# Layer 0 of a two-layer pixel block: sign change of the means on GpSimd, and a new order on ScalarE, TensorE and VectorE

## Chip, core and metric

One core of a Trainium2 chip runs the whole program in one launch. The metric is the device time of that launch in microseconds, the median of several runs. The core has five instruction queues: TensorE (PE in the profile, with PEld for its weight loads), VectorE (DVE), ScalarE (ACT), GpSimd (POOL) and SyncE (SP), which here only issues DMAs. Each runs its instructions in the order in which they are written and meets the others at semaphores.

## What is computed

The input has four images of 128 channels and 128x128 pixels. Each layer adds to x a function of its group-normalised self, pixel by pixel over the channels. Layer 0 calls its block twice, on the image and on its transpose; as the block works on pixels alone, both results are equal and the kernel takes one of them doubled.

```python
def _ln(x, g, b):
    mu = jnp.mean(x, axis=-1, keepdims=True)
    var = jnp.mean(jnp.square(x - mu), axis=-1, keepdims=True)
    return (x - mu) * jax.lax.rsqrt(var + EPS) * g + b
...
t = _ln(t, ln0_g, ln0_b)
y1 = _ln(t, ln1_g, ln1_b)
t = t + jnp.einsum('btc,oc->bto', jax.nn.sigmoid(y1) * y1, W_out)
wht = jnp.einsum('btc,oc->bto', _ln(t, ln2_g, ln2_b), W_whiten)
k = jnp.square(jax.nn.relu(jnp.einsum('btc,hc->bth', wht, W_key)))
r = jax.nn.sigmoid(jnp.einsum('btc,oc->bto', wht, W_recep))
t = t + r * jnp.einsum('bth,ch->btc', k, W_value)
...
# layer 1, per pixel, on group-normalised x
ek = jnp.exp(k); eB = jnp.exp(B)
out = q * (jnp.einsum('ji,bit->bjt', eB, ek * v) / jnp.einsum('ji,bit->bjt', eB, ek))
x = x + jnp.einsum('oj,bjt->bot', Wm, out)
```

## The kernel before

Two images lie in SBUF at a time, channels on the 128 partitions. Layer 0 goes through each in 32 tiles of 512 pixels. A tile is turned so that pixels lie on partitions, in four pieces of 128 columns, because the three normalisations are over channels: a mean and a variance are then one number per partition and piece, so 128x4 for a tile.

The work of a tile is spread over five steps. Step g works on tile g-1 (first norm), g-2 (second norm, sigmoid product, out projection), g-3 (third norm), g-4 (keys, squares, the gate r) and g-5 (last sum), called n1 to n5 in the code. Each engine has its own `step(g)`, and the order of lines in it is the order of its queue; nothing else sets it. There are 128 + 5 steps. After each image's tiles `layer_1` runs 16 pairs of tiles. In steps 8 to 29 of the first three images VectorE also takes the statistics of the next image's 32 blocks (`next_stats`, gn_in, L774), one or two a step.

The way of a tile: ScalarE scales it (gx, L530); TensorE turns it into bank 0; VectorE takes statistics (halves[0], L739), aggregates them (moment[0], L750) and centres (L799); ScalarE scales by rstd[0] (u, L517); GpSimd adds the bias (t0, L623). VectorE takes the statistics of t0 (halves[1]) and a step later moment[1]. From moment[i], for i = 1 and 2, VectorE makes minus_mean[i], the mean times -1 (L755); GpSimd raises the variance to the power -0.5 (rstd[i], L601) and multiplies the two (shift[i], L604); ScalarE then applies both (normed[i], L491). TensorE turns normed[1] back (back1), ScalarE takes silu of it (s, L522), TensorE multiplies by the out weights (w), VectorE adds (t1, named t in the profile, L827), and t1 goes through the third norm likewise into bank 7. ScalarE copies that rounded (z_hi, L535), VectorE keeps the rest (z_lo, `low`, L762); `keys` and the gate r are products of three passes each (L331 to L333); relu (L503), square on GpSimd (L592), `values` on TensorE (L342), tanh of r (th, L540), and VectorE's L805, L809 and L812 put the result into xs.

The lines that the change is about, on VectorE in `moments` and on GpSimd in `rsqrt`:

```python
v.tensor_scalar(minus_mean[i][:, :], moment[i][:, 0::2], -1.0, None, ALU.mult)  # VectorE
...
wait(pool, moment_ready[i] if i == 0 else minus_ready[i], n + 1)                  # GpSimd
tt(rstd[i][:, :], var, minus_half[:, :], ALU.pow)
tt(shift[i][:, :], minus_mean[i][:, :], rstd[i][:, :], ALU.mult)
```

Of the kernel before, what the change touches and what calls it, by code (L numbers as in the profile page):

```python
# [67 lines left out]
def piece(i):  # L68
    return slice(i * C, (i + 1) * C)


def preact_kernel(nc, x, consts, vecs, rows, w_whiten, w_key_t, w_recep_t, w_value_t, w_out_t,
                  w_qkv_t, b_t, w_m_t, out):
    with ExitStack() as ctx:
# [198 lines left out]
        def _(pe):  # L273
# [71 lines left out]
            def step(g):  # L345

                n1, n2, n3, n4, n5 = (g - i for i in range(1, 6))
                behind = behind_layer_1(g)
                pairs_done = (g // TILES) * PAIRS
                if not behind:  # L350
                    values(n5, 1)
                    values(n5, 2)
                if on(g, 1):
                    if behind:
                        pe.wait_ge(ys_ready, pairs_done * 2)
                    wait(pe, gx_ready, n1 + 1)
                    wait(pe, u_ready, n1)
                    transpose_pieces(bank[0], gx).then_inc(pix_done, 1)
                if not behind:
                    keys(n4, 0)  # L360
                    keys(n4, 1)
                values(n5, 3)
                if on(g, 2):
                    wait(pe, silu_ready, n2)
                    for part in (1, 2):
                        if norm_at(g, part):
                            small_free(*norm_at(g, part), part)
                    wait(pe, normed_ready[1], n2 + 1)
                    transpose_pieces(bank[1], normed[1]).then_inc(back_done[1], 1)
                if on(g, 3):  # L370
                    wait(pe, tanh_ready, n5 + 1)
                    wait(pe, t1_ready, n3 + 1)
                    transpose_pieces(bank[6], t1).then_inc(tback_done, 1)
                keys(n4, 2)
                keys(n4, 3)
                if on(g, 4):
                    wait(pe, acc_ready, n3 + 1)
                    product(bank[6][:, :], piece(HJ)).then_inc(r_done, 1)
                if on(g, 2):
                    wait(pe, t1_ready, n2)  # L380
                    wait(pe, silu_ready, n2 + 1)
                    for i in range(PIECES):
                        last = one(bank[2][:, piece(i)], s[:, piece(i)], two_out_t[:, :])
                    last.then_inc(w_done, 1)
                for part in (1, 2):
                    if norm_at(g, part - 1):
                        group_norm(*norm_at(g, part - 1), part)
                if not starts_layer_1(g):
                    values(n4, 0)
                if on(g, 3):  # L390
                    wait(pe, z_lo_ready, n3)
                    wait(pe, normed_ready[2], n3 + 1)
                    transpose_pieces(bank[7], normed[2]).then_inc(back_done[2], 1)
# [82 lines left out]
        def _(act):  # L476
# [29 lines left out]
            def step(g):  # L506

                n1, n2, n3, n4 = (g - i for i in range(1, 5))
                norm(1, n2)
                relu(n4, 0)  # L510
                relu(n4, 1)
                if on(g, 1):
                    wait(act, t0_ready, n1)
                    wait(act, centred, n1 + 1)
                    wait(act, rstd_ready[0], n1 + 1)
                    for q in range(PIECES):
                        last = f(u0[:, piece(q)], bank[0][:, piece(q)], ACT.Copy, scale=rstd[0][:, q:q + 1])  # L517
                    last.then_inc(u_ready, 1)
                if on(g, 2):
                    wait(act, w_done, n2)  # L520
                    wait(act, back_done[1], n2 + 1)
                    f(s[:, :], bank[1][:, :], ACT.Silu, bias=b1, scale=g1).then_inc(silu_ready, 1)  # L522
                norm(2, n3)
                relu(n4, 2)
                if on(g, 0):
                    b, t = divmod(g, TILES)
                    if t == 0:
                        act.wait_ge(gn_dve, (norms_before(b, 0) + 1) * GN_DVE)
                    wait(act, pix_done, g)
                    f(gx[:, :], tile_at(g), ACT.Identity, bias=shift_in[b % 2][:, :],  # L530
                      scale=gain_in[b % 2][:, :]).then_inc(gx_ready, 1)
                if on(g, 3):
                    wait(act, r_done, n3)
                    wait(act, back_done[2], n3 + 1)
                    f(z_hi[:, :], bank[7][:, :], ACT.Copy).then_inc(z_hi_ready, 1)  # L535
                relu(n4, 3)
                if on(g, 4):
                    wait(act, ff_ready, n4)
                    wait(act, r_done, n4 + 1)
                    f(th[:, :], bank[6][:, :], ACT.Tanh, bias=half_bias_r[:, :], scale=0.5).then_inc(tanh_ready, 1)  # L540
# [31 lines left out]
        def _(pool):  # L572
# [21 lines left out]
            def rsqrt(i, n):  # L594

                if 0 <= n < ALL:
                    if i == 1:
                        wait(pool, normed_ready[1], n)
                    wait(pool, moment_ready[i] if i == 0 else minus_ready[i], n + 1)
                    var = moment[i][:, 1::2]  # L600
                    tt(rstd[i][:, :], var, minus_half[:, :], ALU.pow).then_inc(rstd_ready[i], 1)  # L601
                    if i:
                        wait(pool, rstd_ready[i], n + 1)
                        tt(shift[i][:, :], minus_mean[i][:, :], rstd[i][:, :], ALU.mult).then_inc(shift_ready[i], 1)  # L604

# [47 lines left out]
        def _(dve):  # L653
# [88 lines left out]
            def moments(i, n):  # L742

                if not 0 <= n < ALL:
                    return
                wait(dve, halves_ready[i], n + 1)
                if i == 1:
                    wait(dve, rstd_ready[1], n)
                for q in range(PIECES):
                    last = v.bn_aggr(moment[i][:, 2 * q:2 * q + 2], halves[i][:, q * STAT:(q + 1) * STAT])  # L750
                last.then_inc(moment_ready[i], 1)
                if i:
                    wait(dve, shift_ready[i], n)
                    wait(dve, moment_ready[i], n + 1)
                    v.tensor_scalar(minus_mean[i][:, :], moment[i][:, 0::2], -1.0, None, ALU.mult)\  # L755
                     .then_inc(minus_ready[i], 1)

            def low(n):

# [16 lines left out]
            def step(g):  # L776
# [4 lines left out]
                for part in range(3):  # L781
                    if norm_at(g, part):
                        group_norm(*norm_at(g, part), part)
                moments(1, n2)
                if on(g, 3):
                    wait(dve, t1_ready, n3 + 1)
                    halves_of(2, n3, t1)
                if not behind_layer_1(g):
                    low(n4)
                moments(2, n3)  # L790
                if on(g, 1):
                    wait(dve, pix_done, n1 + 1)
# [98 lines left out]
```

## Time and profile before

| | |
|---|---|
| median of 3 runs | 1762.05 us (1760.88 to 1762.69) |
| the profiled execution | 1757.87 us, span 1755.7 us |
| granted TensorE clock, mean | 0.987 |
| TensorE busy | 1630.3 us (93%) |
| VectorE busy | 1585.6 us (90%) |
| ScalarE busy | 1417.9 us (81%) |
| GpSimd busy | 1358.9 us (77%) |
| minus_mean on VectorE, L755 | 256 rows, 129.4 us |
| rstd on GpSimd, L601 | 384 rows, 387.9 us |
| squares on GpSimd, L592 | 512 rows, 532.4 us |
| chain that ended last | VectorE 64%, ScalarE 18%, TensorE 10%, issue 6% |

The median is 4.2 us above the profiled execution, whose rows are used throughout. A row of the time line has the start, the duration, the engine, the line, the operation, what it writes and reads, how many instructions it stands for, and in brackets the idle time before it with what ended it. Rows of one engine overlap a little, by 0.04 us on GpSimd and by 0.1 us or so on VectorE and ScalarE, so the pace of an engine is read from starts and not from durations. TensorE's ends are modelled, and its rows touch each other even where it waits.

### The profile page before, as it was taken

Reading aid. Unit: us, or ns where it says so; the run is one execution under the profiler, and the core shown is the slowest. Engines: PE = TensorE matmul, PEld = TensorE weight load, DVE = VectorE, ACT = ScalarE, POOL = GpSimd, SP = SyncE. Lnnn points to the kernel's source line nnn. Section 1 sums busy time; section 2 is a strip of 40 time slices with the busy share of each in tenths; the row PEclk is TensorE's granted clock in tenths of the full one; section 3 lists DMA queues with packets and bytes.
Section 4 is the critical chain, followed back from the end, with each engine's and each line's share of the span. In section 5 each row is a group of like instructions: output and inputs, shape, how many; then the busy total and the mean of one; then the engine's idle time right before and its main releaser. Section 6 shows DMA issues by size and latency. Waiting matters only on the chain.

```text
span 1755.7 us, 28793 instructions
## 1 busy us (share of the span) xinstructions
PE 1630.3 (93%) x7646; PEld 950.9 (54%) x7646; DVE 1585.6 (90%) x5005; ACT 1417.9 (81%) x2954; POOL 1358.9 (77%) x1491
## 2 busy tenths in 40 slices
PE   1799999998989999999898999999989899999897
PEld 1566666665226666666323666666622566666421
DVE  6799999997988999999798999999979799999497
ACT  0798888888758888889776888888877689999575
POOL 0688888887668888888677888888857788888476
PEclk9999999999999999999999999999999999999998
DMA  8200000000351000000054000000012100000012
GB/s 314 96 1 1 1 1 1 1 1 1 134 202 49 1 1 1 1 1 1 1 211 173 1 1 1 1 1 1 1 49 96 49 1 1 1 1 1 1 73 120
DMA packets 11341, 70.10 MB, mean 40 GB/s; under 512 B 1456, under 2 KB 2864, under 8 KB 2992
## 3 DMA queue, kind: packets, MB, share of 16 engines
q1 hardware_dynamic: 11184, 68.30, 10.2%
q8 instruction: 63, 1.03, 0.2%
q14 instruction: 94, 0.77, 0.1%
HBM read 34.74 MB, written 33.55 MB: 39 GB/s over the span
## 4 chain that ended last, share of the span: by engine, by line
DVE 64%; ACT 18%; PE 10%; issue 6%; POOL 1%; DVEq 1%; DMA 0%; SPq 0%; ACTq 0%; POOLq 0%
DVE halves L739 13%; DVE rec L840 9%; ACT normed L491 8%; DVE bank L799 8%; DVE moment L750 8%; DVE minus_mean L755 7%; PE bank L277 7%; ACT u L517 5%; DVE z_lo L762 4%; ACT s L522 3%; DVE t L827 3%; DVE gn_in L774 2%; DVE o L847 2%; DVE ratio L843 2%; DVE xs L812 1%
## 5 line engine op out<-in xcount | busy, mean ns | idle before, releaser
L592 POOL TENSOR_TENSOR kk<-kk 128x512 f32<-128x512 f32 x512 | 532.4, 1040 | 66.3 <-ACT kk L503 66.3
L342 PE MATMUL bank<-kk,value_t 128*128 128x512 f32 x1024 | 513.9, 604 | 0.0
L601 POOL TENSOR_TENSOR rstd<-moment,minus_half 128x4 f32<-128x4 f32 x384 | 387.9, 1010 | 67.0 <-DVE minus_mean L755 50.2
L503 ACT ACTIVATE kk<-bank,bias_kr 128x512 f32<-128x512 f32 x512 | 336.8, 682 | 2.3 <-PE bank L333 2.2
L331 PE MATMUL bank<-z_hi,wkr_hi 128*128 128x512 f32 x640 | 291.2, 455 | 14.2 <-DVE z_lo L762 13.1
L333 PE MATMUL bank<-z_lo,wkr_hi 128*128 128x512 f32 x640 | 254.0, 397 | 0.0
L332 PE MATMUL bank<-z_hi,wkr_lo 128*128 128x512 f32 x640 | 253.3, 396 | 0.0
L840 DVE RECIPROCAL rec<-bank 128x512 f32<-128x512 f32 x64 | 214.5, 3352 | 35.2 <-PE bank L277 34.2
L342 PEld LDWEIGHTS bank<-kk,value_t 128*128 128x128 f32 x1024 | 165.6, 190 | 96.9 <-POOL kk L592 76.7
L281 PEld LDWEIGHTS bank<-cst,normed 128*128 128x128 f32 x1024 | 128.4, 142 | 154.5 <-issue 149.5
L491 ACT ACTIVATE normed<-t,shift,rstd 128x128 f32<-128x128 f32 x512 | 211.7, 506 | 0.0
L517 ACT ACTIVATE u<-bank,rstd 128x128 f32<-128x128 f32 x512 | 146.0, 368 | 78.4 <-DVE bank L799 78.3
L277 PE MATMUL bank<-xs,qkv_g 128*64 128x512 f32 x768 | 188.6, 623 | 7.6 <-ACT e_swap L559 7.6
L647 POOL TENSOR_TENSOR xs<-xs,ys 128x512 f32<-128x512 f32 x128 | 160.2, 1273 | 24.3 <-ACT ys L567 24.3
L281 PE MATMUL bank<-cst,normed 128*128 128x128 f32 x1024 | 156.1, 276 | 20.3 <-ACT normed L491 20.3
L642 POOL TENSOR_TENSOR ev_swap<-e_swap,v_swap 128x512 f32<-128x512 f32 x64 | 81.5, 1273 | 113.7 <-ACT v_swap L562 107.2
L331 PEld LDWEIGHTS bank<-z_hi,wkr_hi 128*128 128x128 f32 x640 | 121.0, 189 | 83.2 <-DVE xs L809 40.3
L750 DVE BATCH_NORM_AGGREGATE moment<-halves 128x2 f32<-128x9 f32 x1536 | 151.2, 159 | 4.7
L755 DVE TENSOR_SCALAR minus_mean<-moment 128x4 f32<-128x4 f32 x256 | 129.4, 506 | 27.0
L277 PE MATMUL bank<-two_out_t,s 128*128 128x128 f32 x1024 | 145.9, 286 | 3.8 <-ACT s L522 3.7
L799 DVE SCALAR_TENSOR_TENSOR bank<-bank,moment,g_row 128x128 f32<-128x128 f32 x512 | 145.2, 352 | 4.5
L277 PEld LDWEIGHTS bank<-two_out_t,s 128*128 128x128 f32 x1024 | 126.1, 193 | 35.0 <-issue 32.0
(89 smaller groups left out, 2982.2 us busy)
## 6 DMA issues: line engine op xcount, KB each, us to landing
xs<-x SPq DMA_DIRECT2D x32, 1024.0 KB, 4.9
out<-xs SPq DMA_DIRECT2D x32, 1024.0 KB, 3.9
key_t<-w_key_t SPq DMA_DIRECT2D x1, 256.0 KB, 5.8
value_t<-w_value_t SPq DMA_DIRECT2D x1, 256.0 KB, 4.9
cst<-consts SPq DMA_DIRECT2D x1, 128.0 KB, 6.7
row<-rows SPq DMA_DIRECT2D x1, 128.0 KB, 6.0
qkv_t<-w_qkv_t SPq DMA_DIRECT2D x1, 96.0 KB, 5.1
kk<-w_whiten SPq DMA_DIRECT2D x1, 64.0 KB, 5.8
```

Of the source, the lines that this page charges most:

```text
L277: return mm(dst, lhs, rhs, start=True, stop=True)
L281: last = nc.tensor.transpose(dst[:, piece(i)], src[:, piece(i)], ident)
L331: mm(dst, wkr_hi[:, w], z_hi[:, :], start=True, stop=False)
L333: return mm(dst, wkr_hi[:, w], z_lo[:, :], start=False, stop=True)
L342: mm(bank[5][:, :], value_t[:, piece(j)], kk[:, j * TILE:(j + 1) * TILE], start=(j == 0), stop=(j == HJ - 1)).then_inc(v_done, 1)
L491: last = f(normed[i][:, piece(q)], x[:, piece(q)], ACT.Identity, bias=shift[i][:, q:q + 1], scale=rstd[i][:, q:q + 1])
L503: f(kk[:, j * TILE:(j + 1) * TILE], bank[3 + j % 2][:, :], ACT.Relu, bias=bias_kr[:, j:j + 1]).then_inc(relu_ready, 1)
L592: tt(k, k, k, ALU.mult).then_inc(k_ready, 1)
L601: tt(rstd[i][:, :], var, minus_half[:, :], ALU.pow).then_inc(rstd_ready[i], 1)
L750: last = v.bn_aggr(moment[i][:, 2 * q:2 * q + 2], halves[i][:, q * STAT:(q + 1) * STAT])
L799: last = v.scalar_tensor_tensor(out=x, in0=x, scalar=moment[0][:, 2 * q:2 * q + 1], in1=g_row[:, :], op0=ALU.subtract, op1=ALU.mult)
L840: v.reciprocal(rec[:, :], den_bank[:, :]).then_inc(rec_ready, 1)
```

## The change

VectorE no longer makes minus_mean. GpSimd does, ahead of each power, on its own queue, and waits for it (and for the power) before the product that makes the shift. VectorE's guard of moment[1] waits for the product instead of the power. Besides, in layer 0: ScalarE computes s ahead of u, and relu 3 and z_hi ahead of gx; TensorE multiplies by the out weights (w) ahead of the product for the gate r; VectorE makes z_lo ahead of the statistics of t1.

```diff
@@ TensorE, step
                 keys(n4, 3)
-                if on(g, 4):
-                    wait(pe, acc_ready, n3 + 1)
-                    product(bank[6][:, :], piece(HJ)).then_inc(r_done, 1)
                 if on(g, 2):
...
                     last.then_inc(w_done, 1)
+                if on(g, 4):
+                    wait(pe, acc_ready, n3 + 1)
+                    product(bank[6][:, :], piece(HJ)).then_inc(r_done, 1)
@@ ScalarE, step
                 relu(n4, 1)
+                if on(g, 2):
+                    wait(act, w_done, n2)
+                    wait(act, back_done[1], n2 + 1)
+                    f(s[:, :], bank[1][:, :], ACT.Silu, bias=b1, scale=g1).then_inc(silu_ready, 1)
                 if on(g, 1):
...
-                if on(g, 2):
-                    wait(act, w_done, n2)
-                    wait(act, back_done[1], n2 + 1)
-                    f(s[:, :], bank[1][:, :], ACT.Silu, bias=b1, scale=g1).then_inc(silu_ready, 1)
                 norm(2, n3)
                 relu(n4, 2)
+                relu(n4, 3)
+                if on(g, 3):
+                    wait(act, r_done, n3)
+                    wait(act, back_done[2], n3 + 1)
+                    f(z_hi[:, :], bank[7][:, :], ACT.Copy).then_inc(z_hi_ready, 1)
                 if on(g, 0):
...
-                if on(g, 3):
-                    wait(act, r_done, n3)
-                    wait(act, back_done[2], n3 + 1)
-                    f(z_hi[:, :], bank[7][:, :], ACT.Copy).then_inc(z_hi_ready, 1)
-                relu(n4, 3)
@@ GpSimd, rsqrt
-                    wait(pool, moment_ready[i] if i == 0 else minus_ready[i], n + 1)
+                    wait(pool, moment_ready[i], n + 1)
+                    if i:
+                        nc.gpsimd.tensor_scalar(minus_mean[i][:, :], moment[i][:, 0::2], -1.0, None, ALU.mult)\
+                          .then_inc(minus_ready[i], 1)
                     var = moment[i][:, 1::2]
                     tt(rstd[i][:, :], var, minus_half[:, :], ALU.pow).then_inc(rstd_ready[i], 1)
                     if i:
+                        wait(pool, minus_ready[i], n + 1)
                         wait(pool, rstd_ready[i], n + 1)
@@ VectorE, moments
                 if i == 1:
-                    wait(dve, rstd_ready[1], n)
+                    wait(dve, shift_ready[1], n)
...
-                if i:
-                    wait(dve, shift_ready[i], n)
-                    wait(dve, moment_ready[i], n + 1)
-                    v.tensor_scalar(minus_mean[i][:, :], moment[i][:, 0::2], -1.0, None, ALU.mult)\
-                     .then_inc(minus_ready[i], 1)
@@ VectorE, step
                 moments(1, n2)
+                if not behind_layer_1(g):
+                    low(n4)
                 if on(g, 3):
                     wait(dve, t1_ready, n3 + 1)
                     halves_of(2, n3, t1)
-                if not behind_layer_1(g):
-                    low(n4)
                 moments(2, n3)
```

VectorE's queue from moment[1] to the centring of one step of layer 0, before:

```order
L750 BN_AGGR moment<-halves 128x2 [waits rstd1_ready,halves1_ready]
L750 BN_AGGR moment<-halves 128x2 x3
L755 TENSOR_SCALAR minus_mean<-moment 128x4 [waits moment1_ready,shift1_ready]
L739 BN_STATS halves<-t 128x6 [waits t1_ready]
L739 BN_STATS halves<-t 128x6 x3
L762 TENSOR_TENSOR z_lo<-bank,z_hi 128x512 [waits z_hi_ready]
L750 BN_AGGR moment<-halves 128x2 [waits halves2_ready]
L750 BN_AGGR moment<-halves 128x2 x3
L755 TENSOR_SCALAR minus_mean<-moment 128x4 [waits moment2_ready,shift2_ready]
L739 BN_STATS halves<-bank 128x6 [waits pix_done]
```

The same place of the changed kernel, whose line numbers are other ones (L754, L743 and L761 for L750, L739 and L762):

```order
L754 BN_AGGR moment<-halves 128x2 [waits shift1_ready,halves1_ready]
L754 BN_AGGR moment<-halves 128x2 x3
L761 TENSOR_TENSOR z_lo<-bank,z_hi 128x512 [waits z_hi_ready]
L743 BN_STATS halves<-t 128x6 [waits t1_ready]
L743 BN_STATS halves<-t 128x6 x3
L754 BN_AGGR moment<-halves 128x2 [waits halves2_ready]
L754 BN_AGGR moment<-halves 128x2 x3
L743 BN_STATS halves<-bank 128x6 [waits pix_done]
```

Both minus_mean rows are gone from VectorE, and z_lo stands ahead of the statistics of t1. GpSimd's queue at the two powers and the square between them, before:

```order
L601 TENSOR_TENSOR rstd<-moment,minus_half 128x4 [waits minus1_ready,normed1_ready]
L604 TENSOR_TENSOR shift<-minus_mean,rstd 128x4 [waits rstd1_ready]
L592 TENSOR_TENSOR kk<-kk 128x512 [waits relu_ready]
L601 TENSOR_TENSOR rstd<-moment,minus_half 128x4 [waits minus2_ready]
L604 TENSOR_TENSOR shift<-minus_mean,rstd 128x4 [waits rstd2_ready]
```

And in the changed kernel (L604 and L608 for L601 and L604):

```order
L601 TENSOR_SCALAR minus_mean<-moment 128x4 [waits moment1_ready,normed1_ready]
L604 TENSOR_TENSOR rstd<-moment,minus_half 128x4
L608 TENSOR_TENSOR shift<-minus_mean,rstd 128x4 [waits rstd1_ready,minus1_ready]
L592 TENSOR_TENSOR kk<-kk 128x512 [waits relu_ready]
L601 TENSOR_SCALAR minus_mean<-moment 128x4 [waits moment2_ready]
L604 TENSOR_TENSOR rstd<-moment,minus_half 128x4
L608 TENSOR_TENSOR shift<-minus_mean,rstd 128x4 [waits rstd2_ready,minus2_ready]
```

The sign change stands ahead of each power and takes over its wait. ScalarE's queue from relu 0 and 1 to th, before:

```order
L503 ACTIVATE kk<-bank,bias_kr 128x512 [waits k_done,v_done] x2
L517 ACTIVATE u<-bank,rstd 128x128 [waits rstd0_ready,centred,t0_ready]
L517 ACTIVATE u<-bank,rstd 128x128 x3
L522 ACTIVATE s<-bank,vec 128x512 [waits back1_done,w_done]
L491 ACTIVATE normed<-t,shift,rstd 128x128 [waits shift2_ready,back2_done]
L491 ACTIVATE normed<-t,shift,rstd 128x128 x3
L503 ACTIVATE kk<-bank,bias_kr 128x512 [waits k_done,v_done]
L530 ACTIVATE gx<-xs,shift_in,gain_in 128x512 [waits pix_done]
L535 ACTIVATE z_hi<-bank 128x512 [waits back2_done,r_done]
L503 ACTIVATE kk<-bank,bias_kr 128x512 [waits k_done,v_done]
L540 ACTIVATE th<-bank,half_bias_r 128x512 [waits r_done,ff_ready]
```

And in the changed kernel:

```order
L503 ACTIVATE kk<-bank,bias_kr 128x512 [waits k_done,v_done] x2
L515 ACTIVATE s<-bank,vec 128x512 [waits back1_done,w_done]
L521 ACTIVATE u<-bank,rstd 128x128 [waits rstd0_ready,centred,t0_ready]
L521 ACTIVATE u<-bank,rstd 128x128 x3
L491 ACTIVATE normed<-t,shift,rstd 128x128 [waits shift2_ready,back2_done]
L491 ACTIVATE normed<-t,shift,rstd 128x128 x3
L503 ACTIVATE kk<-bank,bias_kr 128x512 [waits k_done,v_done] x2
L529 ACTIVATE z_hi<-bank 128x512 [waits back2_done,r_done]
L535 ACTIVATE gx<-xs,shift_in,gain_in 128x512 [waits pix_done]
L540 ACTIVATE th<-bank,half_bias_r 128x512 [waits r_done,ff_ready]
```

s moved ahead of u, and gx went behind the last relu and z_hi.

## Rows read from the trace of the kernel before

**Rows 1.** The view of one tile, minus_mean: count, shortest/median/longest in ns, first and last start.
```profile
L755 DVE TENSOR_SCALAR minus_mean<-moment x256: 169/526/989, 44.1 to 1634.6; 128x4 f32<-128x4 f32 x128
L604 POOL TENSOR_TENSOR shift<-minus_mean,rstd x256: 198/201/204, 45.5 to 1636.3; 128x4 f32<-128x4 f32 x128
```

**Rows 2.** Time line of VectorE in a step without statistics: start, duration, what.
```profile
1462.49 0.39 DVE L750 BATCH_NORM_AGGREGATE moment<-halves 128x2 f32<-128x9 f32 x4
1462.99 0.53 DVE L755 TENSOR_SCALAR minus_mean<-moment 128x4 f32<-128x4 f32 x1
1463.43 0.86 DVE L739 BATCH_NORM_STATS2 halves<-t 128x6 f32<-128x128 f32 x4
...
1464.81 0.39 DVE L750 BATCH_NORM_AGGREGATE moment<-halves 128x2 f32<-128x9 f32 x4
1465.30 0.68 DVE L755 TENSOR_SCALAR minus_mean<-moment 128x4 f32<-128x4 f32 x1
1465.89 0.88 DVE L739 BATCH_NORM_STATS2 halves<-bank 128x6 f32<-128x128 f32 x4
1466.80 0.40 DVE L750 BATCH_NORM_AGGREGATE moment<-halves 128x2 f32<-128x9 f32 x4
```

**Rows 3.** Time line of GpSimd over the same step, from t0 to t0.
```profile
1459.75 1.29 POOL L623 TENSOR_TENSOR t_odd<-u,b_row 128x512 f32<-128x512 f32 x1 [0.43 <-ACT u L517]
1461.00 1.04 POOL L592 TENSOR_TENSOR kk<-kk 128x512 f32<-128x512 f32 x1
1462.45 1.04 POOL L592 TENSOR_TENSOR kk<-kk 128x512 f32<-128x512 f32 x1 [0.42 <-ACT kk L503]
1463.66 1.01 POOL L601 TENSOR_TENSOR rstd<-moment,minus_half 128x4 f32<-128x4 f32 x1 [0.17 <-DVE minus_mean L755]
...
1464.91 1.04 POOL L592 TENSOR_TENSOR kk<-kk 128x512 f32<-128x512 f32 x1
1466.05 1.01 POOL L601 TENSOR_TENSOR rstd<-moment,minus_half 128x4 f32<-128x4 f32 x1
...
1468.27 1.04 POOL L592 TENSOR_TENSOR kk<-kk 128x512 f32<-128x512 f32 x1
1469.74 1.29 POOL L623 TENSOR_TENSOR t_even<-u,b_row 128x512 f32<-128x512 f32 x1 [0.42 <-ACT u L517]
```

**Rows 4.** Time line of VectorE, the centring around two steps with one and two blocks.
```profile
269.34 1.14 DVE L799 SCALAR_TENSOR_TENSOR bank<-bank,moment,g_row 128x128 f32<-128x128 f32 x4
...
289.71 1.14 DVE L799 SCALAR_TENSOR_TENSOR bank<-bank,moment,g_row 128x128 f32<-128x128 f32 x4
```

**Rows 5.** Groups of instructions by line: busy us, mean ns | idle before, releaser.
```profile
L585 POOL TENSOR_TENSOR gain_in<-gn_tmp,minus_half 128x1 f32<-128x1 f32 x4 | 2.2, 557 | 33.7 <-DVE gn_tmp L711 33.7
```

**Rows 6.** Time line of ScalarE in that step and at the end of it.
```profile
1462.25 0.83 ACT L530 ACTIVATE gx<-xs,shift_in,gain_in 128x512 f32<-128x512 f32 x1
1462.95 0.61 ACT L535 ACTIVATE z_hi<-bank 128x512 fp32r<-128x512 f32 x1
...
1468.46 1.14 ACT L517 ACTIVATE u<-bank,rstd 128x128 f32<-128x128 f32 x4 [0.61 <-DVE bank L799]
1469.47 0.80 ACT L522 ACTIVATE s<-bank,vec 128x512 f32<-128x512 f32 x1
```

**Rows 7.** Time line of TensorE's matmuls in that step; ends are modelled.
```profile
1459.62 0.50 PE L331 MATMUL bank<-z_hi,wkr_hi 128*128 128x512 f32 x1
...
1462.25 0.60 PE L281 MATMUL bank<-cst,normed 128*128 128x128 f32 x4
1462.69 1.99 PE L342 MATMUL bank<-kk,value_t 128*128 128x512 f32 x4
1464.51 0.60 PE L281 MATMUL bank<-cst,gx 128*128 128x128 f32 x4
1464.94 0.50 PE L331 MATMUL bank<-z_hi,wkr_hi 128*128 128x512 f32 x1
...
1465.74 0.39 PE L331 MATMUL bank<-z_hi,wkr_hi 128*128 128x512 f32 x1
```

## The prediction

> **What bounds the kernel now.** I read the busy shares first, then one undisturbed step of layer 0 engine by engine, because shares alone mislead here: all four engines are between 77% and 93% busy. Layer 0 runs 128 tiles through a pipeline five tiles deep, so 133 steps, and layer 1 stands between the images; the change touches layer 0 alone. In the last image, where no statistics are taken for a next one, a step repeats every 9.99 us (1459.75 to 1469.74 in [rows 3]). In three images 22 steps each also take 32 blocks of input statistics, so 30 steps have two blocks and 103 have one or none. Two neighbours, one with one block and one with two, take 20.37 us (269.34 to 289.71 in [rows 4]); with the first at 9.99 the second needs 10.38, and a single block costs nothing.
>
> In a step of 9.99 us the chain runs through VectorE's centring (L799), then on ScalarE through u, s and the second normalisation, and back into VectorE at t, after which VectorE has no idle time worth the name down to the next L799. What the reader is to see in [rows 2] is the odd one in that stretch: the sign change of four numbers per partition. It lasts 0.53 us for one mean and 0.68 us for the other, and both end with an operation of another engine: 1462.99+0.53 = 1463.52 beside GpSimd's square 1462.45+1.04 = 1463.49, and 1465.30+0.68 = 1465.98 beside 1464.91+1.04 = 1465.95 [rows 2, 3]. Its shortest row is 0.17 us and its median 0.53 [rows 1]. So VectorE stands still until GpSimd's square is finished, and then does 0.17 us of work.
>
> **The change on VectorE.** Between moment and the next statistics there are 0.94 us (1462.49 to 1463.43) and 1.08 us (1464.81 to 1465.89) [rows 2]. Four aggregations with nothing behind them that waits take about 0.32 (an estimate: the row's 0.39 less the 0.07 or so by which rows overlap). That gives back 0.62 and 0.76. The subtraction for z_lo no longer stands between the statistics of t and their aggregation, so this pair gets the handoff that the pair on the bank has, 0.91 (1465.89 to 1466.80) [rows 2], where it had 0.78: 0.13 more. And 0.28 of the 9.99 is VectorE waiting for t0 and for its start-up. VectorE alone would need 9.99 - 0.62 - 0.76 + 0.13 - 0.28 = 8.46 us without statistics. With two blocks the first sign change is already undisturbed, so only 0.62 - (0.53 - 0.17) = 0.26 returns there: 10.38 - 0.26 - 0.76 + 0.13 = 9.49 us. VectorE stops being the bound everywhere, if barely in the 30 steps.
>
> **On GpSimd.** It gains two instructions of 128x4 a step, 256 in all, and nothing in the trace is that operation on that engine. The nearest row is its product of the same size with two inputs, 0.20 us [rows 1]. From above the nearest is a power of a single column, 0.56 us [rows 5]; from below I allow half of the product, 0.10. I take n = 0.20: no power is in it, and one input is read instead of two. A gain is excluded, for these are added instructions on a queue in order. Of the 9.99 us three waits go: the square that waits for relu 2 (1461.00 to 1462.45, where 1.00 would do, its 1.04 less the 0.04 by which such rows overlap: 0.45), since s no longer stands before it on ScalarE; the power after the third square (1462.45 to 1463.66, 1.21 for 1.00: 0.21) and the one after the fourth (1464.91 to 1466.05, 1.14 for 1.00: 0.14), both of which waited for a sign change held up by that very square. The wait for u stays: 1468.27 to 1469.74 is 1.47. Today u follows the centring; it will follow the power just ahead of the square, which ends some 0.06 us nearer to it, so 1.41 remain [rows 3, 6]. That makes GpSimd's round 9.99 - 0.45 - 0.21 - 0.14 - 0.06 + 2n = 9.13 + 2n = 9.53 us at n = 0.20. The two added waits ahead of the shift are met before the power ends and cost nothing while they are.
>
> **On ScalarE.** s used to start behind u (1469.47), while ScalarE idled 0.61 us before u [rows 6]. s costs 0.66 of its queue (its 0.80 less overlap) and now stands in that hole. The hole hides it because u cannot start before the power of the first norm is out, and this power now has two sign changes ahead of it. If that cover were gone, the 0.66 us minus the hole would be 0.05 us a step, 7 us in all. Behind u the second normalisation starts 0.66 us sooner, which is what frees relu 2 and t. relu 3 and z_hi ahead of gx: relu 3 waits for keys that are long done, z_hi for its transpose as before.
>
> **On TensorE.** It shows no idle row, so its round must be read from starts. A first pass over 512 columns whose operands were there in time has a row of 0.39 us (1465.74), but the one of the product for r has 0.50 (1459.62), its operand having come only once L809 was done, and so has the first key (1464.94), which waited for z_lo [rows 7]. With w ahead of r, L809 will be over by then, and z_lo is asked for earlier: 2 x 0.11 us return, plus some 0.05 by which r itself starts late. 9.99 - 0.27 = 9.72 us. A further 0.10 sits in the wait of the values for the third square (four passes from 1462.69 to 1464.51, 1.82 for 1.72) [rows 7]. That wait stays, as GpSimd's round ends with that square, but it may shrink: between 9.62 and 9.72 I take 9.67.
>
> **The sum.** The largest round decides: TensorE 9.67, GpSimd 9.53, VectorE 8.46. 103 steps save 9.99 - 9.67 = 0.32, together 33 us. In the 30 steps with two blocks VectorE's 9.49 is close enough under it that a late z_hi shows; I take 9.80: 10.38 - 9.80 = 0.58, together 17 us. From the 50 us I take 3 for the steps in which the pipeline fills, drains or stands beside layer 1. The profiled execution lasted 1757.87 us, so 1711; the median of the runs shown lies 4.2 us above it, which gives 1715 us.
>
> **What a rule would make of it.** The product of 0.20 us is the nearest thing to the added operation, yet it is a row of another instruction. If GpSimd instead takes twice what VectorE takes undisturbed, n = 2 x 0.17 = 0.34 and its round is 9.13 + 0.68 = 9.81. The Trainium skill says so (GPSIMD Engine Reference, section Key points): for elementwise work VectorE is structurally about twice as fast. This speaks against moving such an operation at all.
>
> **Rivals.**
> 1. Twice VectorE's price, n = 0.34: 103 steps at 9.81 save 0.18, 30 at 9.90 save 0.48, 33 us less 3: 1732 us with the offset. For it: GpSimd's product over 128x4, 0.20, is above VectorE's 0.17 [rows 1], though it is of another operation. Against: 0.20 us for two inputs of that size.
> 2. TensorE at its bare pace: if the wait for the third square goes too and VectorE never holds anyone, all 133 steps run at 9.55 to 9.60, 103 x 0.42 + 30 x 0.80 = 67 us: 1695 us.
> 3. gx becomes late. It now stands behind z_hi, which waits for a transpose that TensorE issues at 1462.25 and has done 0.60 us later; 0.10 to z_hi, 0.61 for it, 0.83 for gx, less 0.12 of overlap, and 0.06 on to TensorE make 2.08 us after 1462.25, and TensorE asks for gx at 1464.51, 2.26 us after it [rows 6, 7]. The margin of 0.18 us hangs on four handoffs. If they fall 0.38 us behind, every step is 0.20 longer than forecast: 50 - 27 = 23 us less 3: 1742 us.
> 4. Slower: the sign change is dear on GpSimd. Its round passes 9.99 from n = 0.43 on. At the power's 0.56 [rows 5] it is 10.25: 103 steps lose 0.26, the 30 gain next to nothing: 1757.87 + 27 + 4.2 = 1789 us. One mechanism, in the two places of the GpSimd queue, and every engine waits behind it, since the power of the first norm releases u.
> 5. The stall moves rather than goes: some chain I have not followed keeps the step near 9.99, and only the 30 steps gain. Some 5 us or nothing: 1757 to 1762 us.
>
> **How the numbers follow.** Forecast 0.57, rival 1 0.13, rival 2 0.08, rival 3 0.07, rival 4 0.10, rival 5 0.05. The forecast with rivals 1 to 3 and half of n's upper room makes the range: 1694 (rival 2) to 1744, which leaves out rival 4, rival 5 and a bit of the edges. A difference of 0.2% is about what a measurement of this kernel can tell from none. Faster by more: 0.57 + 0.13 + 0.08 + 0.07 = 0.85, plus 0.01 of rival 5: 0.86. Within: 0.04. Slower: 0.10.
>
> **What would show it.** Right: the rows of minus_mean on GpSimd at 0.15 to 0.25 us; no VectorE row in layer 0 that ends with a square; VectorE idle before its statistics of t0 for half a us and more; GpSimd's square of relu 2 without idle time before it; the first pass of r at 0.23; a step without statistics of 9.6 to 9.7 us in the last image. TensorE's busy share goes up to some 95%, VectorE's falls to about 85%. Wrong: minus_mean on GpSimd over 0.4 us; idle time of TensorE's loads before the gx transposes, released by gx; ScalarE's u released by s rather than by the power or the centring; steps with two blocks still above 10.1 us.

## The result and the profile after

The changed kernel took 1718.92 us (median of 4 runs, 1715.41 to 1720.93) beside 1761.47 us for the one before: a ratio of 0.9766, 95% interval 0.9755 to 0.9778. The forecast was 1715 us. The profiled execution lasted 1719.74 us with a span of 1717.7, 38 us less than the one before (1757.87); the medians stand 42.6 us apart.

The busy shares, from the page of the changed kernel:

```profile
PE 1600.2 (93%) x7646; PEld 968.1 (56%) x7646; DVE 1472.4 (86%) x4749; ACT 1433.2 (83%) x2954; POOL 1402.3 (82%) x1747
POOL 26%; ACT 24%; PE 24%; DVE 17%; issue 8%; DMA 0%; SPq 0%; POOLq 0%; DVEq 0%; ACTq 0%
```

The first row is the busy time of each engine, the second the chain that ended last. VectorE lost 113 us of busy time and fell from 64% of the chain to 17%. GpSimd gained 43 us and leads the chain, but only just. Followed back over a stretch of the last image, the chain runs through TensorE's rows alone in one (1426 to 1447 us) and mostly through GpSimd's and ScalarE's in another (1500 to 1590 us). TensorE's rows touch each other even where it waits, so the chain cannot say which engine bounds a step. GpSimd's queue in a step of the last image, as in [rows 3]:

```profile
1436.70 1.28 POOL L627 TENSOR_TENSOR t_even<-u,b_row 128x512 f32<-128x512 f32 x1 [0.39 <-ACT u L521]
1437.94 2.04 POOL L592 TENSOR_TENSOR kk<-kk 128x512 f32<-128x512 f32 x2
1439.95 0.23 POOL L601 TENSOR_SCALAR minus_mean<-moment 128x4 f32<-128x4 f32 x1
1440.14 1.04 POOL L604 TENSOR_TENSOR rstd<-moment,minus_half 128x4 f32<-128x4 f32 x1
1441.32 0.20 POOL L608 TENSOR_TENSOR shift<-minus_mean,rstd 128x4 f32<-128x4 f32 x1
1441.47 1.04 POOL L592 TENSOR_TENSOR kk<-kk 128x512 f32<-128x512 f32 x1
1442.48 0.23 POOL L601 TENSOR_SCALAR minus_mean<-moment 128x4 f32<-128x4 f32 x1
1442.67 1.04 POOL L604 TENSOR_TENSOR rstd<-moment,minus_half 128x4 f32<-128x4 f32 x1
1443.85 0.20 POOL L608 TENSOR_TENSOR shift<-minus_mean,rstd 128x4 f32<-128x4 f32 x1
...
1446.41 1.29 POOL L627 TENSOR_TENSOR t_odd<-u,b_row 128x512 f32<-128x512 f32 x1 [0.39 <-ACT u L521]
```

From t0 to t0 it is 1446.41 - 1436.70 = 9.71 us where it was 9.99. GpSimd now goes through the round with one idle row, 0.39 us for u; the waits for relu 2 and for the sign changes are gone. VectorE at the start of the same step, which answers to [rows 2]:

```profile
1436.40 0.69 DVE L818 BATCH_NORM_STATS2 gn_out<-xs 128x6 f32<-128x512 f32 x1
1438.02 0.87 DVE L743 BATCH_NORM_STATS2 halves<-t_even 128x6 f32<-128x128 f32 x4 [0.92 <-POOL t_even L627]
1438.81 0.67 DVE L826 TENSOR_TENSOR t<-bank,t_odd 128x512 f32<-128x512 f32 x1
1439.40 0.39 DVE L754 BATCH_NORM_AGGREGATE moment<-halves 128x2 f32<-128x9 f32 x4
1440.01 0.69 DVE L761 TENSOR_TENSOR z_lo<-bank,z_hi 128x512 fp32r<-128x512 f32 x1 [0.23 <-ACT z_hi L529]
```

It waits 0.92 us for t0 and 0.23 us for z_hi. TensorE's weight loads in that step:

```profile
1440.03 0.30 PEld L342 LDWEIGHTS bank<-kk,value_t 128*128 128x128 f32 x2 [0.70 <-POOL kk L592]
1440.73 0.62 PEld L281 LDWEIGHTS bank<-cst,gx 128*128 128x128 f32 x4 [0.40 <-ACT gx L535]
```

The values wait for the third square, which ends at 1437.94 + 2.04 = 1439.98, and gx is late for its loads as well. Which of these waits counts the chain does not show, so it is left to the experiments.

The steps with two blocks, which needed 10.38 us in [rows 4]: the centring rows in the same part of an image, around a step with two blocks and its neighbour with one:

```profile
646.23 1.13 DVE L798 SCALAR_TENSOR_TENSOR bank<-bank,moment,g_row 128x128 f32<-128x128 f32 x4
...
655.99 1.14 DVE L798 SCALAR_TENSOR_TENSOR bank<-bank,moment,g_row 128x128 f32<-128x128 f32 x4
```

That step has 9.76 us; a step with two blocks and its neighbour together come to 19.43 us or so, so both sorts take 9.71 to 9.73. So 103 steps save 0.28 and 30 save 0.67, together 49 us, and 38 arrive between the two profiled executions. Layer 0 can be added up in four stretches of the two traces, each from the statistics of its first finished tile (gn_out) to those of its last before a layer 1: 348.9 us fall to 334.9 in the first, 319.1 to 306.5 in the second, 319.1 to 307.0 in the third and 272.6 to 266.1 in the last: 45 us. The 4 us that are missing from the 49 belong to the steps beside layer 1, which save less, and to those outside the stretches. Given back are 1.7 us before the statistics of the first finished tile (79.4 to 81.1) and 5.8 us in the passages into and out of layer 1, for instance 15.05 for 13.13 us from the last o of the second layer 1 to the next such statistics. So 11 of the 49 us do not arrive, 7.5 of them in these places.

### The profile page after: what moved, and what is told of

Read it like the earlier page. It is cut to its first block, busy times and chain, and to the rows that moved or that the text cites. A ratio compares the mean times of both kernels' runs of the same rounds, so it can differ in the third digit from the quotient of the medians.

```text
span 1717.7 us, 28795 instructions
## 1 busy us (share of the span) xinstructions
PE 1600.2 (93%) x7646; PEld 968.1 (56%) x7646; DVE 1472.4 (86%) x4749; ACT 1433.2 (83%) x2954; POOL 1402.3 (82%) x1747
## 4 chain that ended last, share of the span: by engine, by line
POOL 26%; ACT 24%; PE 24%; DVE 17%; issue 8%; DMA 0%; SPq 0%; POOLq 0%; DVEq 0%; ACTq 0%
DVE rec L839 9%; POOL kk L592 9%; ACT normed L491 8%; PE bank L277 7%; PE bank L342 7%; POOL rstd L604 6%; ACT kk L503 6%; ACT u L521 5%; ACT s L515 4%; POOL t_odd L627 4%; POOL t_even L627 4%; PE bank L281 3%; PE bank L333 2%; PE bank L331 2%; PE bank L332 2%
## 5 line engine op out<-in xcount | busy, mean ns | idle before, releaser
L342 PE MATMUL bank<-kk,value_t 128*128 128x512 f32 x1024 | 523.9, 611 | 5.3 <-POOL kk L592 4.7
L604 POOL TENSOR_TENSOR rstd<-moment,minus_half 128x4 f32<-128x4 f32 x384 | 394.3, 1027 | 4.2 <-DVE moment L754 3.8
L503 ACT ACTIVATE kk<-bank,bias_kr 128x512 f32<-128x512 f32 x512 | 320.8, 679 | 3.9 <-PE bank L333 3.9
L331 PE MATMUL bank<-z_hi,wkr_hi 128*128 128x512 f32 x640 | 286.6, 448 | 0.0
L342 PEld LDWEIGHTS bank<-kk,value_t 128*128 128x128 f32 x1024 | 171.1, 188 | 127.5 <-POOL kk L592 97.8
L754 DVE BATCH_NORM_AGGREGATE moment<-halves 128x2 f32<-128x9 f32 x1536 | 152.9, 162 | 8.9
L277 PEld LDWEIGHTS bank<-two_out_t,s 128*128 128x128 f32 x1024 | 137.2, 195 | 14.1 <-issue 1.7
L491 ACT ACTIVATE normed<-t_even,shift,rstd 128x128 f32<-128x128 f32 x256 | 105.6, 483 | 44.5 <-POOL shift L608 44.5
L277 PE MATMUL bank<-two_out_t,s 128*128 128x128 f32 x1024 | 138.3, 279 | 1.9 <-ACT s L515 1.9
L333 PEld LDWEIGHTS bank<-z_lo,wkr_hi 128*128 128x128 f32 x640 | 121.0, 189 | 27.7
```

What stands on the lines that cost most here:

```text
L277: return mm(dst, lhs, rhs, start=True, stop=True)
L331: mm(dst, wkr_hi[:, w], z_hi[:, :], start=True, stop=False)
L333: return mm(dst, wkr_hi[:, w], z_lo[:, :], start=False, stop=True)
L342: mm(bank[5][:, :], value_t[:, piece(j)], kk[:, j * TILE:(j + 1) * TILE], start=(j == 0), stop=(j == HJ - 1)).then_inc(v_done, 1)
L491: last = f(normed[i][:, piece(q)], x[:, piece(q)], ACT.Identity, bias=shift[i][:, q:q + 1], scale=rstd[i][:, q:q + 1])
L503: f(kk[:, j * TILE:(j + 1) * TILE], bank[3 + j % 2][:, :], ACT.Relu, bias=bias_kr[:, j:j + 1]).then_inc(relu_ready, 1)
```

## The experiments

Each was timed beside the kernel before on one chip in three rounds. The steps named are of the last image, without statistics, unless blocks are named.

**The sign change alone.** The kernel before, with only the parts on `rsqrt` and `moments` of the diff; all four orders stay.

```diff
 # GpSimd, on the kernel before
+nc.gpsimd.tensor_scalar(minus_mean[i][:, :], moment[i][:, 0::2], -1.0, None, ALU.mult).then_inc(minus_ready[i], 1)
 # VectorE
-v.tensor_scalar(minus_mean[i][:, :], moment[i][:, 0::2], -1.0, None, ALU.mult).then_inc(minus_ready[i], 1)
```

> The kernel before with the sign change on GpSimd alone; all orders stay as before. Theory (GpSimd's round, with its wait for u, is what sets the step of the changed kernel): with s still between u and the second normalisation the square of relu 2 keeps its wait of 0.45 us, so GpSimd's round is 9.13 + 0.45 + 2 x 0.28 = 10.14 us, 103 steps lose 0.15 and 30 gain 0.24: about +8 us, 1769 us. Rival (the stall of VectorE was all that mattered, TensorE sets the step): 9.72 us a step, about 1717 us.

Measured: 1770.69 us, ratio 1.0059 (1.0040 to 1.0077), slower by 0.6%, which is small but clear of the interval. Its GpSimd queue, time line:

```profile
1501.61 1.28 POOL L627 TENSOR_TENSOR t_even<-u,b_row 128x512 f32<-128x512 f32 x1 [0.39 <-ACT u L517]
1502.85 1.04 POOL L592 TENSOR_TENSOR kk<-kk 128x512 f32<-128x512 f32 x1
1504.31 1.04 POOL L592 TENSOR_TENSOR kk<-kk 128x512 f32<-128x512 f32 x1 [0.42 <-ACT kk L503]
...
1511.78 1.27 POOL L627 TENSOR_TENSOR t_odd<-u,b_row 128x512 f32<-128x512 f32 x1 [0.39 <-ACT u L517]
```

A round of 10.17 us, with the wait for relu 2 that the orders remove. The stall of VectorE is gone here as well. That helps the steps with two blocks, which fall from 10.38 to 10.17 us, and the others rise from 9.99 to 10.17 with GpSimd's longer round, so the whole gets slower.

**The orders alone.** The changed kernel with the sign change back on VectorE.

```diff
 # VectorE, on the changed kernel
+v.tensor_scalar(minus_mean[i][:, :], moment[i][:, 0::2], -1.0, None, ALU.mult).then_inc(minus_ready[i], 1)
 # GpSimd
-nc.gpsimd.tensor_scalar(minus_mean[i][:, :], moment[i][:, 0::2], -1.0, None, ALU.mult).then_inc(minus_ready[i], 1)
```

> The changed kernel with the sign change back on VectorE; all new orders stay. Theory: VectorE still stands still at both sign changes, its own round is 9.99 - 0.28 + 0.13 = 9.84 us, 10.5 with two blocks: 15 us saved, 4 lost, about 1750 us. Rival (the orders bring the gain, through s in ScalarE's idle time): close to the changed kernel, 1720 to 1730 us.

Measured: 1740.27 us, ratio 0.988 (0.9859 to 0.9900), between the two. The view of its tile minus_mean shows why it did better than the theory had it:

```profile
L755 DVE TENSOR_SCALAR minus_mean<-moment x256: 170/171/578, 44.4 to 1616.8; 128x4 f32<-128x4 f32 x128
```

The median is 0.171 us where it was 0.526 [rows 1]. In the new rhythm the first sign change of a step meets no square; the second still stands, for 0.4 to 0.6 us. Its steps without statistics take 9.63 us, less than the 9.71 of the changed kernel, and a pair with one and two blocks takes 20.17 us against 19.43. So the orders alone are enough for the gain in plain steps, and taking work off VectorE brings it where VectorE has statistics to make.

**The sign change twice.** The changed kernel with a further one into a spare tile ahead of each.

```diff
+nc.gpsimd.tensor_scalar(spare[i][:, :], moment[i][:, 0::2], -1.0, None, ALU.mult)
 nc.gpsimd.tensor_scalar(minus_mean[i][:, :], moment[i][:, 0::2], -1.0, None, ALU.mult).then_inc(minus_ready[i], 1)
```

> The changed kernel with each sign change on GpSimd done twice, once into a spare tile. Theory (GpSimd sets the step): 2 x 0.19 us more in each of 133 steps, +50 us, about 1769 us. Rival (TensorE sets it, GpSimd has room): less than +15 us.

Measured: 1761.75 us, ratio 1.0007 (0.9997 to 1.0017), 43 us over the changed kernel. The step grew from 9.71 to 10.10 us, by 0.39, which is twice the 0.19 us from one such row to the next:

```profile
1505.38 0.23 POOL L602 TENSOR_SCALAR spare<-moment 128x4 f32<-128x4 f32 x1
1505.57 0.22 POOL L603 TENSOR_SCALAR minus_mean<-moment 128x4 f32<-128x4 f32 x1
```

All that GpSimd is given in a step comes out in the step, so its queue, with the handoff to ScalarE's u and back, has no slack at 9.71 us. TensorE's forecast 9.67 us as the bound of the step falls with it.

**One wait.** The changed kernel without the second wait ahead of the shift.

```diff
-                        wait(pool, minus_ready[i], n + 1)
                         wait(pool, rstd_ready[i], n + 1)
```

> The changed kernel without the second wait ahead of the shift; the wait for the power remains. Theory: from the start of the power to that of the shift there are 1.18 us after the change and were 1.09 before it; if the second wait is the cause, 0.09 comes back twice a step. GpSimd's round 9.53, TensorE's then the larger at 9.6: between -12 and -24 us, 1695 to 1707 us. Rival (the power itself got slower, or GpSimd is not the bound): no change, 1719 us.

Measured: 1708.13 us, ratio 0.9703 (0.9684 to 0.9721), 10.8 us under the changed kernel and the fastest of all. Its queue:

```profile
1503.45 1.04 POOL L604 TENSOR_TENSOR rstd<-moment,minus_half 128x4 f32<-128x4 f32 x1
1504.56 0.20 POOL L607 TENSOR_TENSOR shift<-minus_mean,rstd 128x4 f32<-128x4 f32 x1
```

1.11 us from the power to the shift, so 0.07 of the 0.09 came back, twice a step. The step is 9.63 us, though: only 0.08 of the 0.14 us comes out, so something else has begun to count. On GpSimd the wait for u has grown from 0.39 to 0.43 us, and on ScalarE u now starts 0.68 us after s, right behind it, where it started 0.75 us after s in the changed kernel and waited for the power. Which engine sets the 9.63 us no run shows; the kernel with the orders alone also stops there. TensorE's loads for gx wait there too:

```profile
1504.12 0.54 PEld L281 LDWEIGHTS bank<-cst,gx 128*128 128x128 f32 x4 [0.49 <-ACT gx L535]
```

**Four single columns.** The kernel before, with the sign change on VectorE written otherwise.

```diff
-v.tensor_scalar(minus_mean[i][:, :], moment[i][:, 0::2], -1.0, None, ALU.mult)
+for q in range(PIECES):
+    last = v.tensor_scalar(minus_mean[i][:, q:q + 1], moment[i][:, 2 * q:2 * q + 1], -1.0, None, ALU.mult)
```

> The kernel before, its sign change on VectorE written as four instructions of one column instead of one of four. Theory (VectorE stands still because this form of instruction needs something that GpSimd's square holds; a single column does not): no row of it ends with a square, the four take about 0.35 us together, the step falls towards TensorE's 9.72: 1725 to 1740 us. Rival (the wait is of the semaphore or of any VectorE read of that tile beside GpSimd): the rows still end with the square, 1762 us or more.

Measured: 1727.26 us, ratio 0.9824 (0.9805 to 0.9843). In the view of the tile, 1024 of them now, and on the time lines of VectorE and GpSimd:

```profile
L756 DVE TENSOR_SCALAR minus_mean<-moment x1024: 140/145/157, 44.1 to 1602.5; 128x1 f32<-128x1 f32 x171
```

```profile
1506.71 0.34 DVE L756 TENSOR_SCALAR minus_mean<-moment 128x1 f32<-128x1 f32 x4
```

```profile
1506.32 1.04 POOL L592 TENSOR_TENSOR kk<-kk 128x512 f32<-128x512 f32 x1
```

The four begin 0.39 us into a square and end 0.31 us before it does; none of the 1024 takes more than 0.157 us. The same arithmetic on the same numbers beside the same square, so what waited was the form of the instruction. This agrees with the Trainium skill (SBUF — State Buffer, section Who interferes with whom): VectorE's tensor_scalar can enter a mode that also takes the pair of ports it shares with GpSimd, and whoever comes second stands until the other is through. The trace shows the standing and its end with the square; the port itself no run here shows.

With all the old orders a step without statistics takes 9.61 us in this kernel, less than in the changed one: once VectorE no longer stands and GpSimd is given nothing, such steps do not need the orders. What it loses to the changed kernel it loses in the steps with two blocks, which take 10.21 us.

**The same with the new orders.** 

```diff
 # VectorE, on the kernel with the orders alone
-v.tensor_scalar(minus_mean[i][:, :], moment[i][:, 0::2], -1.0, None, ALU.mult)
+for q in range(PIECES):
+    last = v.tensor_scalar(minus_mean[i][:, q:q + 1], moment[i][:, 2 * q:2 * q + 1], -1.0, None, ALU.mult)
```

> The new orders with the sign change on VectorE in four instructions of one column, the second wait gone with it. GpSimd's round is 9.15 us, VectorE's 9.99 - 0.28 + 0.13 less the stalls, about 9.2, and about 10.1 with two blocks. Theory (each engine's round decides where it is the largest): 103 steps at 9.6, 30 at 10.1: about 1705 to 1715 us. Rival (VectorE hides the second block elsewhere too): 1700 us.

Measured: 1739.36 us, ratio 0.9887 (0.9865 to 0.9908), 12 us slower than with the old orders. Neither side was right. In the steps with blocks VectorE is back-to-back: 9.75 us with one and 10.34 with two, where the old orders have 9.62 and 10.21. That difference of 0.13 us is what the prediction charged for putting statistics and their aggregation side by side. In steps without statistics it is 9.70 against 9.61, and there VectorE is not the bound, as it waits 0.55 us for t0. GpSimd waits too, at both ends of its round:

```profile
1504.65 1.28 POOL L623 TENSOR_TENSOR t_odd<-u,b_row 128x512 f32<-128x512 f32 x1 [0.75 <-ACT u L521]
1508.33 1.02 POOL L601 TENSOR_TENSOR rstd<-moment,minus_half 128x4 f32<-128x4 f32 x1 [0.39 <-DVE minus_mean L756]
```

The rows suggest a loop through three engines: t0, its statistics and sign change on VectorE, power and shift on GpSimd, the normalisation, relu and u on ScalarE, and the next t0. With s ahead of u the 0.66 us of s stand in it. No run tests this, so the cause in plain steps stays open.

**The sign change on ScalarE.**

```diff
+                minus(1, n2)
                 norm(1, n2)
+                minus(2, n3)
                 relu(n4, 0)
 # minus: f(minus_mean[i][:, :], moment[i][:, 0::2], ACT.Copy, scale=-1.0), and none on GpSimd
```

> The changed kernel with both sign changes on ScalarE, ahead of and behind the first of its normalisations in a step. Theory (GpSimd sets the step): its round loses 2 x 0.19 us; ScalarE has room but the first sign change comes just before it is needed, some 0.2 us late. TensorE is then the bound at 9.6: 1700 to 1710 us. Rival (TensorE or gx is the bound already): 1719 us or more, since ScalarE gets longer.

Measured: 1709.41 us, ratio 0.9723 (0.9705 to 0.9741), 9.5 us under the changed kernel. GpSimd's queue there:

```profile
1505.13 1.01 POOL L610 TENSOR_TENSOR rstd<-moment,minus_half 128x4 f32<-128x4 f32 x1
1506.65 0.20 POOL L614 TENSOR_TENSOR shift<-minus_mean,rstd 128x4 f32<-128x4 f32 x1 [0.50 <-ACT minus_mean L500]
```

The step is 9.73 us, no better than 9.71: GpSimd saves two rows of 0.19 and waits 0.50 for the first, which stands behind th on ScalarE. The time is the one expected, the reason is not, and so it was luck: of the 13 us by which its span lies under the changed kernel's, 6 are won in the passages around layer 1, 2 ahead of the first finished tile and 5 in the stretches of layer 0 ahead of the last image.

**Three orders taken back one by one,** each on the changed kernel: gx ahead of z_hi and relu 3; r ahead of w; z_lo behind the statistics of t1.

```diff
 # gx_first, ScalarE: gx, then z_hi, then relu(n4, 3)
-relu(n4, 3); z_hi; gx
+gx; z_hi; relu(n4, 3)
 # r_before_w, TensorE
-w; product(bank[6][:, :], piece(HJ))
+product(bank[6][:, :], piece(HJ)); w
 # z_lo_behind, VectorE
-low(n4); halves_of(2, n3, t1)
+halves_of(2, n3, t1); low(n4)
```

> The changed kernel with gx back ahead of z_hi and relu 3. Theory (GpSimd sets the step, TensorE's late load for gx is hidden in its wait for the third square): within 3 us of 1719. Rival (gx is late and binds): 0.1 us a step, about 1705 us.

> The changed kernel with the product for r back ahead of w on TensorE. Theory (GpSimd sets the step and TensorE has 0.1 us of room): r waits again for VectorE's L808 only if that is late, which it is no more; within 5 us of 1719. Rival (the swap itself saves the 0.16 us that r was late): +21 us, 1740 us.

> The changed kernel with z_lo back behind the statistics of t1 on VectorE. Theory: z_lo is ready 0.2 to 0.6 us later, the keys wait for it, but VectorE no longer waits 0.23 us for z_hi: within 8 us of 1719. Rival (the keys are on the path): +0.3 us a step, about 1755 us.

Measured: 1720.55, 1719.50 and 1720.83 us, ratios 0.9780 (0.9761 to 0.9798), 0.9771 (0.9750 to 0.9791) and 0.9780 (0.9759 to 0.9802). None can be told from the changed kernel. r_before_w does not lengthen TensorE's queue: by starts r and w together take 1.59 us in either order (from 1436.24 to 1437.83 in the changed kernel), so it shows that this order is worth nothing here, and not how much room TensorE has. gx is late for TensorE's loads, 54.5 us of it in all, and that is covered.

**gx first, with one wait.** The edits of both.

```diff
-                        wait(pool, minus_ready[i], n + 1)
-relu(n4, 3); z_hi; gx
+gx; z_hi; relu(n4, 3)
```

> The changed kernel without the second wait ahead of the shift, and with gx back ahead of z_hi and relu 3. In the kernel with one wait TensorE's loads for gx still wait 0.49 us for it. Theory: with GpSimd's round at 9.6 TensorE is as near to being the bound, so an earlier gx gives 0.05 to 0.1 us a step: 1695 to 1702 us. Rival (the load is hidden behind the matmuls ahead of it, as in the changed kernel): 1708 us.

Measured: 1709.82 us, ratio 0.9720 (0.9699 to 0.9741), the same as one wait alone. gx does not count at 9.63 us a step either.

**The fourth order taken back:** s behind u, on the changed kernel.

```diff
-s; u
+u; s
```

> The changed kernel with s back behind u. Theory: u is let go by the power anyway, so s in front of it was free; behind it, s delays relu 2 by 0.66 us and GpSimd's square waits again, some 0.35 to 0.45 us a step: 1765 to 1778 us. Rival (s only moves idle time of ScalarE): 1719 us.

Measured: 1798.12 us, ratio 1.0223 (1.0203 to 1.0242), slower than any other. The expectation named one wait and there are two. GpSimd's square stands again:

```profile
1503.65 1.04 POOL L592 TENSOR_TENSOR kk<-kk 128x512 f32<-128x512 f32 x1 [0.45 <-ACT kk L503]
1504.65 0.23 POOL L601 TENSOR_SCALAR minus_mean<-moment 128x4 f32<-128x4 f32 x1
...
1507.45 0.23 POOL L601 TENSOR_SCALAR minus_mean<-moment 128x4 f32<-128x4 f32 x1 [0.24 <-DVE moment L754]
```

and TensorE, with w now ahead of r, has nothing else to do while s is made:

```profile
1501.61 1.13 PE L277 MATMUL bank<-two_out_t,s 128*128 128x128 f32 x8 [0.67 <-ACT s L522]
```

All behind w is late with it: back2, z_hi, z_lo, and with them the second moment, for which GpSimd waits the other 0.24 us. VectorE's row of z_lo:

```profile
1505.45 0.69 DVE L761 TENSOR_TENSOR z_lo<-bank,z_hi 128x512 fp32r<-128x512 f32 x1 [1.38 <-ACT z_hi L529]
```

0.45 + 0.24 = 0.69 of the 0.74 us by which the step grew (10.45 for 9.71). The first wait is in negation_only as well, where s is behind u too; the second is not there. That kernel has the old place of w, but also the old places of gx and z_lo, so that w ahead of r makes the second wait is read from the rows and not tested by itself.

## Why the prediction was right, and where it was not

The total was 3.9 us off, and part of that closeness is luck. Between the profiled executions 47 us less were forecast (1711) and 38 came (1719.74), so the sum was 8.7 us off. The forecast then added 4.2 us, by which the median before lay above its profiled execution; after the change the median lies 0.8 us below it, and that gives 5 us back. Of the 8.7 us about 4 are the steps without two blocks and 8 the edges, and the steps with two blocks return 3.

**The bound.** The prediction had TensorE at 9.67 us and GpSimd at 9.53. It is GpSimd, at 9.71, which negation_twice shows (all of 0.39 us comes out). That TensorE at 9.67 is not what holds the step is seen in the kernels that run under it: 9.61 us in one_column, 9.63 in one_wait and with the orders alone. The term that was mis-sized is the sentence that the two added waits ahead of the shift "cost nothing". From the start of a power to that of its shift there were 1.09 us before:

```profile
1463.66 1.01 POOL L601 TENSOR_TENSOR rstd<-moment,minus_half 128x4 f32<-128x4 f32 x1 [0.17 <-DVE minus_mean L755]
1464.75 0.20 POOL L604 TENSOR_TENSOR shift<-minus_mean,rstd 128x4 f32<-128x4 f32 x1
```

There are 1.18 now (1440.14 to 1441.32): 0.09 twice a step, and 9.53 + 0.18 = 9.71. The three waits that were to go from GpSimd's round went, within 0.02 us of the forecast. In the kernel with one wait it is 1.11, so 0.07 of the 0.09 is the second wait; what the other 0.02 is no run shows.

**The price of the sign change** on GpSimd was 0.20 us by the row of the product; a row of it has 0.228 and the next one starts 0.19 after it. Rival 1, twice VectorE's undisturbed 0.17, was too high: here it is 0.228 against 0.171, 1.3 times. The Trainium skill's factor of two for elementwise work (GPSIMD Engine Reference, section Key points) is not what the trace shows for an instruction this small. Rival 4 needed 0.43.

**VectorE's stall** was read rightly, and one_column shows it in the kernel before. But the prediction credited the stall's end with the gain and the orders with making room. Alone the sign change loses 10.5 us, alone the orders win 20, together they win 42.6. In plain steps the orders alone move half of the sign changes out of the squares' way and reach 9.63 us, and one_column reaches 9.61 without them.

**Steps with two blocks** were put at 9.80 and take 9.71: z_hi is not late enough to matter. That is 3 us more than forecast. The steps without were 0.04 worse, 4 us.

**s ahead of u** was costed at nothing on the ground that a hole on ScalarE hides it, with 0.05 us a step if the cover went. Taken back from the changed kernel, where w stands ahead of r, it costs 79 us: what it moves is not its own 0.66 us on ScalarE but w on TensorE and relu 2 for GpSimd. The prediction followed relu 2, for which its 0.45 us is what s_behind_u shows, and missed w. What the order is worth with r ahead of w was not measured.

**TensorE's 0.22 us** from r and z_lo was read wrongly. The prediction took a first pass with a row of 0.39 us for one whose operand was there and one of 0.50 for a late one, and named 0.23 for r as a sign. In the changed kernel nothing holds the first pass of r, and it has 0.48 us, 0.31 to the next start:

```profile
1437.05 0.48 PE L331 MATMUL bank<-z_hi,wkr_hi 128*128 128x512 f32 x1
1437.36 0.39 PE L332 MATMUL bank<-z_hi,wkr_lo 128*128 128x512 f32 x1
```

The first key behind the gx transposes has 0.47 there too. So most of the 0.11 us comes with the smaller matmuls ahead of such a pass. r no longer waits for L808, as forecast, but r_before_w and z_lo_behind are as fast. Nor did TensorE's share rise to 95%; it stayed at 93%. TensorE's four passes for the values, which wait for the third square, take 1.88 us by starts (1439.12 to 1441.00) where the prediction reckons 1.72 without a wait. An estimate from that is 9.71 - 0.16 = 9.55 us for TensorE without it, the pace of rival 2, which no kernel here reached. **Rival 3** happened in the loads (0.40 us idle for gx) and cost nothing.

**The edges.** 3 us were taken off for filling, draining and the steps beside layer 1, and 11 were lost: 7.5 us are given back at the start and in the passages, and some 4 are missing in the steps beside layer 1 and outside the stretches. That s with its table load now stands ahead of u in the first step behind layer 1 is one difference there; its share was not measured apart, and why the kernel with the sign change on ScalarE has cheaper passages stays open too.

## What to carry to other kernels

When four engines are within a few per cent of each other, write down each one's round separately, with its waits on the others, and let the largest decide; freeing the one that is the bound gives only the distance to the next, and may give less than nothing if the freed work lands on that next one. Count every wait that is added to a queue which has become the bound, even one that is met long before: here two of them a step were worth 11 us. And an order that moves idle time on one engine should be followed on all engines that its result releases, not just on its own.

## What the runs showed that was not expected

An instruction of four numbers per partition on VectorE waited up to the end of a 1.04 us square on GpSimd, and the same work in four instructions of one number each never did, 0.34 us together against a median of 0.53. That edit of one statement, with no new order and nothing moved, took the kernel before to 1727.26 us, most of the way to the changed kernel. A second wait on a semaphore that was met a full microsecond earlier still cost GpSimd 0.07 us ahead of the next instruction (1.18 against 1.11).
